# The layer work of the last two batches of a fused attention stage moved back by seven beats, the identity's splits forward by four

### What does this kernel compute?

```python
def reference(x, ctx_4096, g_xattn, g_ffn, ...):        # x: (8, 256, 1024) float32
    x = x + tanh(g_xattn[0]) * _L0_xattn_ref(_layernorm(x), ctx_4096, ...)
    x = x + tanh(g_ffn[0]) * einsum('bsd,ed->bse', _layernorm(x), identity)
    x = x + tanh(g_xattn[1]) * _L1_xattn_ref(_layernorm(x), ctx_4096, ctx_4096)
    x = x + tanh(g_ffn[1]) * _L1_ffn_ref(_layernorm(x), w_gate, w_up, w_down, ...)
    return x

def _L0_xattn_ref(x, source, ...):                      # the stage that the change touches
    q = conv1(x, to_q_w, to_q_b)
    k = conv1(source, to_k_w, to_k_b)
    v = k = einsum('bdm,mk->bdk', k, proj_k)
    scores = einsum('bdhn,bdhk->bhnk', heads(q), heads(k)) / DH ** 0.5
    msg = conv1(einsum('bhnk,bdhk->bdhn', softmax(scores), heads(v)), merge_w, merge_b)
    h = relu(batch_norm(conv1(concatenate([x, msg], axis=1), mlp_w1, mlp_b1)))
    return conv1(h, mlp_w2, mlp_b2)
```

### What does the change do?

`layer_beat` maps a beat to the beat whose layer work is done in it. Up to beat 8 of step 7 nothing changes; beats 8 to 14 of step 7 hold no layer work; from beat 15 of step 7 on, every beat holds the layer work that stood seven beats earlier. This concerns layer 1 of batches 6 and 7 and layer 2 of batches 6 and 7, on all four engines, with the message scaling, splits, residuals and stores that belong to them. The programs get one more step. The splits of the identity begin at beat 3 of step 8 instead of beat 7. The order of the pieces of layer work among themselves stays as it was.

```diff
--- before.py
+++ after.py
@@ -201,7 +201,7 @@
 
 
 
-        STEPS = range(-2, BATCH + 2)
+        STEPS = range(-2, BATCH + 3)
         AHEAD, CONSTS, SETUP = 4, 9, 0
         TURNS = (BEATS - AHEAD, BEATS - AHEAD + 1)
         here = lambda b: 0 <= b < BATCH
@@ -234,6 +234,16 @@
             m = k + AHEAD
             return (s + 1, m) if m < BEATS else (s + 2, m - BEATS)
 
+        LATE, LATE_FROM = 7, BEATS * (BATCH - 1) + BEATS // 2
+        def layer_beat(s, k):
+            at = BEATS * s + k
+            if at < LATE_FROM:
+                return s, k
+            return divmod(at - LATE, BEATS) if at >= LATE_FROM + LATE else (-BATCH, 0)
         lots = []
         for w, (src, dst) in enumerate(((ident_t, IT), (wg_t, WG), (wu_t, WU), (wd_t, WD))):
             n = N // src.shape[1]
@@ -246,7 +256,7 @@
 
         IT_LOTS, WG_LOTS, WU_LOTS, WD_LOTS = range(0, 8), range(8, 12), range(12, 16), range(16, 20)
         EARLY = (*WG_LOTS, *WD_LOTS, *WU_LOTS)
-        SPLITS = ((BATCH - 1, 2, EARLY), (BATCH, 7, (*IT_LOTS,)))
+        SPLITS = ((BATCH - 1, 2, EARLY), (BATCH, 3, (*IT_LOTS,)))
         staged = lambda i: STAGES[i % 4] if i < len(EARLY) else LAST_STAGES[i % 4]
         split_order = [n for _, _, of_step in SPLITS for n in of_step]
 
@@ -589,6 +599,16 @@
                 if part == 1:
                     last.then_inc(pw_full[i], 1)
 
+            def layers(s, k):
+                if k < 8:
+                    layer2(s - 2, k // 2, k % 2)
+                if k == 7:
+                    layer1(s - 1, 0, 0)
+                elif k >= 8:
+                    layer1(s - 1, k - 8, 1)
+                    if k < 15:
+                        layer1(s - 1, k - 7, 0)
             def beat(s, k):
                 scores(s, k)
                 maxima(*maxima_at(s, k))
@@ -607,16 +627,9 @@
                     key_top(s + 2)
                 elif k in (5, 6):
                     query(s + 2, k - 3)
-                if k < 8:
-                    layer2(s - 2, k // 2, k % 2)
+                layers(*layer_beat(s, k))
                 if k == 4:
                     query(s + 2, 1)
-                if k == 7:
-                    layer1(s - 1, 0, 0)
-                elif k >= 8:
-                    layer1(s - 1, k - 8, 1)
-                    if k < 15:
-                        layer1(s - 1, k - 7, 0)
                 if k in TURNS:
                     turn_maxima(s + 1, k - TURNS[0])
 
@@ -756,6 +769,14 @@
                 act.wait_ge(again_in[i % 4], 16 * (i // 4 + 1))
                 nc.scalar.activation(lots[n][2][0], lot_view(staged(i), n), ACT.Identity, scale=UP[:, w:w + 1]).then_inc(w_high, 1)
 
+            def layers(s, k):
+                if k in (6, 10):
+                    store(s - 2, k // 8)
+                if k >= 8:
+                    relu(s - 1, k - 8)
+                if k == 11:
+                    load_xr(s)
             def beat(s, k):
                 exponentials(s, k)
                 if k % 2:
@@ -767,14 +788,9 @@
                     source(s + 2)
                 if k in (3, 4, 5, 6):
                     query_high(s + 2, k - 3)
-                if k in (6, 10):
-                    store(s - 2, k // 8)
-                if k >= 8:
-                    relu(s - 1, k - 8)
+                layers(*layer_beat(s, k))
                 if k == 8:
                     load_x(s + 3)
-                elif k == 11:
-                    load_xr(s)
                 if k in TURNS:
                     turned_maxima(s + 1, k - TURNS[0])
                 if split_at(s, k) is not None:
@@ -1138,6 +1154,29 @@
                 dve.wait_ge(w_scale, 4)
                 nc.vector.reciprocal(UP[:], UNIT[:]).then_inc(w_scale, 1)
 
+            def layers(s, k):
+                if k in (2, 4, 6, 8):
+                    residual(s - 2, k // 2 - 1)
+                if k == 0:
+                    low_hidden(s - 2, 2 * HC - 1)
+                elif k == 1:
+                    norm_again(s - 1, 0)
+                elif k == 3:
+                    low_again(s - 1, 0)
+                    norm_again(s - 1, 1)
+                elif k == 4:
+                    low_again(s - 1, 1)
+                    invert(s - 1)
+                elif k == 6:
+                    scale(s - 1, 0)
+                elif k == 7:
+                    scale(s - 1, 1)
+                    low_messages(s - 1, 0)
+                elif k == 8:
+                    low_messages(s - 1, 1)
+                if k >= 9:
+                    low_hidden(s - 1, k - 9)
             def beat(s, k):
                 maxima(*maxima_at(s, k))
                 if k == BEATS - AHEAD - 1:
@@ -1146,43 +1185,23 @@
                     norm_apply(s + 2)
                 elif k == 1:
                     low_x(s + 2, 0)
-                    norm_again(s - 1, 0)
                 elif k == 2:
                     low_x(s + 2, 1)
-                    residual(s - 2, 0)
                     keys(s + 2)
-                elif k == 3:
-                    low_again(s - 1, 0)
-                    norm_again(s - 1, 1)
                 elif k == 4:
-                    residual(s - 2, 1)
                     key_parts(s + 2)
                     query_low(s + 2, 0)
-                    low_again(s - 1, 1)
-                    invert(s - 1)
                 elif k == 5:
                     query_low(s + 2, 1)
-                elif k == 6:
-                    residual(s - 2, 2)
-                    query_low(s + 2, 2)
-                    scale(s - 1, 0)
-                elif k == 7:
-                    query_low(s + 2, 3)
-                    scale(s - 1, 1)
-                    low_messages(s - 1, 0)
-                elif k == 8:
-                    residual(s - 2, 3)
-                    low_messages(s - 1, 1)
+                elif k in (6, 7):
+                    query_low(s + 2, k - 4)
                 elif k in (10, 11):
                     norm_stats(s + 3, k - 10)
                 elif k == 12:
                     norm_aggregate(s + 3)
                 elif k == 14 and s > SETUP:
                     batch_scales(s + 1)
-                if k >= 9:
-                    low_hidden(s - 1, k - 9)
-                elif k == 0:
-                    low_hidden(s - 2, 2 * HC - 1)
+                layers(*layer_beat(s, k))
                 if 0 <= k - LOT_BEAT < len(measured_in(s)):
                     lot_maximum(measured_in(s)[k - LOT_BEAT])
                 before = split_at(s, k - 1) if k else split_at(s - 1, BEATS - 1)
@@ -1298,9 +1317,7 @@
                     n = slice(half * HALF, (half + 1) * HALF)
                     nc.gpsimd.tensor_copy(HH[:, o, n], H[:, o, n]).then_inc(h_high, 1)
 
-            def beat(s, k):
-                if k in (0, 1):
-                    high_x(s + 2, k)
+            def layers(s, k):
                 if k in (1, 3):
                     high_xw(s - 1, k // 2)
                 elif k == 4:
@@ -1309,6 +1326,11 @@
                     high_messages(s - 1, k - 6)
                 elif k >= 8:
                     high_hidden(s - 1, k - 8)
+            def beat(s, k):
+                if k in (0, 1):
+                    high_x(s + 2, k)
+                layers(*layer_beat(s, k))
                 if k == 13:
                     root(s + 3)
                 measure = k - LOT_BEAT
@@ -1328,7 +1350,7 @@
                     for i in range(4):
                         fetch_again(len(EARLY) + i)
 
-            for s in range(BATCH + 2):
+            for s in range(BATCH + 3):
                 for k in range(BEATS):
                     if s == SETUP and k == 0:
                         for n in range(2):
```

### Where does the old version spend its time?

The page is one execution under the profiler, slowest core; times in us unless marked ns, Lnnn a source line. Parts: engine busy times, 40 slices in busy tenths (PEclk is TensorE's granted clock), DMA queues, the critical chain, the costliest instruction groups (busy, mean ns, idle before and its releaser), DMA issues. The chain is left out here.

```text
span 1291.2 us, 16429 instructions
## 1 busy us (share of the span) xinstructions
PE 1068.5 (83%) x5888; PEld 553.2 (43%) x5888; DVE 897.5 (70%) x1708; ACT 563.2 (44%) x814; POOL 322.6 (25%) x281
## 2 busy tenths in 40 slices
PE   3467876999989898898857557899999999999965
PEld 3134432443535353333222224555555555555532
DVE  5586588878877785675454534688888787888862
ACT  0114344554545454454643312455555544445441
POOL 3001012223322231222333200232223322223331
PEclk9678787998999899898969778999999999999988
DMA  6443444748475564542644341111211121122000
GB/s 193 129 139 105 123 141 128 220 133 263 123 232 187 161 176 94 153 131 75 203 155 167 99 183 46 58 66 66 78 70 65 66 82 66 65 79 86 34 17 33
DMA packets 77424, 151.56 MB, mean 117 GB/s; under 512 B 28768, under 2 KB 33504, under 8 KB 76320
## 3 DMA queue, kind: packets, MB, share of 16 engines
q1 hardware_dynamic: 59376, 95.71, 23.7%
q10 hardware_dynamic: 12096, 33.58, 7.7%
q0 software_dynamic: 5872, 21.24, 5.3%
HBM read 106.45 MB, written 44.04 MB: 117 GB/s over the span
## 5 line engine op out<-in xcount | busy, mean ns | idle before, releaser
L1055 DVE TENSOR_REDUCE NMAX<-pm 128x4 f32<-128x512 f32 x256 | 164.2, 684 | 97.1 <-PE pm L394 96.6
L720 ACT ACTIVATE PT<-ps,SCALE 128x512 f32<-128x512 f32 x256 | 161.0, 680 | 115.7 <-PE ps L394 112.7
L1478 PE MATMUL t_pa<-IT,t_XT 128*128 128x512 f16 x768 | 172.5, 381 | 1.5 <-DVE t_XT L1822 1.5
L394 PE MATMUL pm<-WU,IT 128*128 128x256 f16 x512 | 89.3, 292 | 61.2 <-DVE NMAX L1055 40.7
L394 PE MATMUL pw<-INV,W1MP 128*128 128x512 f16 x256 | 94.0, 409 | 49.1 <-DVE MSG L1086 49.1
L1731 POOL TENSOR_TENSOR t_RSTD<-t_VE,t_MHALF 128x1 f32<-128x1 f32 x48 | 33.8, 703 | 328.8 <-DVE t_VE L1776 328.8
L1478 PEld LDWEIGHTS t_pa<-IT,t_XT 128*128 128x128 f16 x768 | 75.4, 98 | 86.5 <-issue 2.0
L741 ACT ACTIVATE H<-pw,HBB,HSB 128x512 f32<-128x512 f32 x64 | 49.8, 778 | 129.1 <-PE pw L394 128.8
L394 PE MATMUL pw<-XW,W1P 128*128 128x512 f16 x384 | 99.5, 397 | 1.9 <-DVE XR L1103 1.9
L1646 ACT ACTIVATE t_XBF<-t_XB,t_NMR,t_RSTD 128x1024 bf16<-128x1024 f32 x16 | 19.8, 1240 | 170.8 <-DVE t_NMR L1780 170.8
L394 PEld LDWEIGHTS pm<-WU,IT 128*128 128x128 f16 x512 | 46.8, 101 | 110.6 <-issue 49.1
(11 more groups left out here) (262 smaller groups left out, 2098.4 us busy)
## 6 DMA issues: line engine op xcount, KB each, us to landing
head_messages<-MU SPq DMA_DIRECT2D x64, 256.0 KB, 3.2
WG<-in_ctx_t ACTq DMA_DIRECT2D x8, 1024.0 KB, 4.9
WD<-in_x ACTq DMA_DIRECT2D x8, 1024.0 KB, 6.5
q_parts<-WD SPq DMA_DIRECT2D x32, 256.0 KB, 2.8
IT<-q_parts SPq DMA_DIRECT2D x64, 128.0 KB, 3.1
XR<-in_x ACTq DMA_DIRECT2D x8, 1024.0 KB, 7.6
MSG<-head_messages SPq DMA_DIRECT2D x16, 512.0 KB
x<-XR ACTq DMA_DIRECT2D x16, 512.0 KB, 6.1
```

The costliest lines, as they stand in the source:

```text
L394: return nc.tensor.matmul(dst, l, r, start=first, stop=last, **kw)
L720: nc.scalar.activation(PT[:, g % 2, 2 * j + e, :], ps[e][:], ACT.Exp, scale=SCALE[:, b % 3:b % 3 + 1]).then_inc(ps_read[e], 1)
L1055: nc.vector.tensor_reduce(NMAX[:, t:t + 2, 2 * p:2 * p + 2], pm[i][:].rearrange("p (t e k) -> p t e k", t=2, k=LAND), AX_X, ALU.max, negat ...
L1478: return nc.tensor.matmul(dst, l, r, start=first, stop=last, **kw)
```

### How long did it take before?

| | |
|---|---|
| time, median of 3 runs | 1292.92 us (1291.0 to 1299.07) |
| the profiled execution | 1292.97 us, span 1291.2 us |
| PE (TensorE matmul) busy | 1068.5 us, 83% of the span |
| DVE (VectorE) busy | 897.5 us, 70% |
| ACT (ScalarE) busy | 563.2 us, 44% |
| POOL (GpSimd) busy | 322.6 us, 25% |
| TensorE idle for the messages' low part, from 600 to 800 us | 34.7 us in 2 waits, the longest 19.0 us |

### What did the forecast say?

The prediction took a chain through layer 1 and the inverse sums in steps 7 and 8, not any engine's total, as the bound. Its terms 7 + 4 - 4 gave 7 us slower: 1300 us, range 1287 to 1310.

### Faster or slower?

New time over old: 1.0136, so slower.

| | before | after |
|---|---|---|
| time, median of 4 runs | 1294.45 us (1291.0 to 1299.07) | 1311.8 us (1307.88 to 1317.65) |
| ratio, after to before | | 1.0136, 95% interval 1.0078 to 1.0193 |
| span of the profiled execution | 1291.2 us | 1313.5 us |

By the ratio the kernel became about 17.6 us slower.

What follows compares the result with a forecast made beforehand.

Steps and rivals of the forecast that it cites:

- a later end of layer 1 of batch 6: Steps 7 and 8, TensorE: layer 1 of batch 6 ends near 697 us instead of 689.73, about 7 us later.
- 4 for the identity's splits: VectorE, ahead of the inversion: three splits of the identity, 1.28 us each, add some 4 us.
- a shorter wait for the inverses: Identity's transfers move away from the wait for the inverses, 15.02 us, which may shorten it by about 4 us.
- only about one of the seven beats fits into the wait: Step 7, ScalarE's 14.28 us wait: only about one beat runs early, the rest start near 661 us.
- layer 1 restarts 16 us later: Step 7: layer 1 of batch 6 can restart only at about 676 us instead of 660.
- layer 2 and the second stage keep their lengths: After the inverses: layer 1 and layer 2 of batch 7 and the whole second stage keep their lengths.
- The strongest case for the other side: Step 7: beats 9 to 15 fit into the wait, kernel about 1281 us; chance of over 1% faster 0.11.

### Why was the prediction wrong?

The main cause of the measured slowdown of 17.6 us is waiting for pieces of the second stage's weights that stand ahead of work on the chain, at two places that are worth about 10 us each. The first: moved back by seven beats, layer 1 of batch 6 stands behind seven beats of scores, and six of these cannot run while its messages are awaited, since ScalarE splits a piece of the weights in most of them and the fetch of those pieces hangs on the same messages; layer 1 restarted 19.3 us later. With the last five of these pieces split behind the scores, and the identity's splits out of the way, the delayed kernel took 1293.59 us against 1296.88 us of the kernel before: the loss was gone. With those pieces left in their beats it took 1305.43 us, so they are worth 10.9 us by the ratios. The second is the meeting of the two parts of the change: the identity's splits, moved forward, met the second inversion (batch 7's inverse sums), moved back, on VectorE. Four of these splits put behind the inversion took 10.0 us from the change's time; the early splits without the delay changed nothing (1297.85 against 1296.88 us).

Point by point, against the prediction of 1300 us (1287 to 1310), where 1311.8 us was measured. Times "from the mark" are counted from VectorE's first write of `INV` for batch 6 in each execution (620.31 us before, 624.67 us after); the stretch runs from this mark to the second stage. The prediction said slower by 7 us, the sum of 7 for a later end of layer 1 of batch 6, 4 for the identity's splits and -4 for a shorter wait for the inverses; the stretch measured 11.4 + 12.0 - 7.6, and 1.1 for what follows, 16.9 us.

- That only about one of the seven beats fits into the wait, because the next piece needs VectorE's split behind the messages: right. The exponentials of one beat ran early, and ScalarE took up the next piece at 665.69 us, 41.0 us from the mark; the forecast had it near 661 us on the clock of the execution before, 40.7 us from its mark.
- That layer 1 restarts 16 us later: it was 19.3 us. The largest part of the difference is a second wait that the forecast left out: ScalarE stood another 2.66 us, until 670.65 us, for a piece that GpSimd could fetch only at 666.62 us. TensorE's clock adds less. In this kernel it was granted 0.62 of full speed on average from 648 to 684 us, a mixture of its two levels of 1.2 and 2.4 GHz, and a group of products of exponentials and values (`pv`) took 1.94 us, where one took 1.07 us ahead of the idle time; but ScalarE waited for TensorE only 0.40 us among these beats, and the last such group, right ahead of the restart, cost 0.9 us more at the lower level, an estimate from the two durations. TensorE's timeline in the kernel after, with a group at the higher level in its first line and the restart in its last; under it stands the window's row, with the granted clock as the third column from the end:
```profile
641.56 1.07 PE L404 MATMUL pv<-PT,VA 128*32 128x512 f32 x8
...
681.60 1.94 PE L404 MATMUL pv<-PT,VA 128*32 128x512 f32 x8
683.47 0.61 PE L404 MATMUL pw<-INV,W1MP 128*128 128x512 f16 x1
```

```profile
648.00:684.00 36.00, 15.09 (x48) 2.36 (x49) 18.22 (x14) 19.50 (x28) 7.43 (x7) 0.62 0.39 134
```

- That its end comes 7 us later: 11.4 us. The eight units ran closer together than before, 20.1 us from the first output to the last against 27.1 us, which gave most of the 7.9 us back; the forecast had given back 9.
- That the identity's splits on VectorE cost 4 us ahead of the inversion: 12.0 us. This is the step that failed: of the 9.9 us by which the sum fell short of the stretch, this term gives 8.0 and the end of layer 1 4.4, the wait for the inverses takes back 3.6, and 1.1 is left. The forecast counted the durations of three splits and took their pieces as landed. The last four pieces are fetched into buffers that VectorE has to free first; the one in question was issued at 706.45 us, beside 1 MB of messages issued at 705.55 us, and ScalarE got it at 718.99 us. VectorE stood 7.1 us for it with the inversion behind. Another 2.8 of the 12.0 us went by ahead of the first write of `INV` for batch 7, where two further splits stood in VectorE's program; the forecast did not count them.
- That the wait for the inverses shortens by 4 us, a figure put down without a sum: it was 7.6 us. In the kernel before, the pieces of the identity went first: from 695 to 700 us GpSimd's queue moved 1.53 MB and SyncE's 0.05 MB, so the messages' load, issued at 695.40 us, was still ahead of the small store of the inverses, which took 9 us to land. After, pieces and load had both ended by 724 us, the store went out at 730.38 us and landed in 1.5 us. How much of this is the pieces' move, which the forecast named, and how much the lateness of the inversion was not measured apart; with the last four splits put behind the inversion, which then ended 10.7 us earlier than in the change, the wait shortened by 4.9 us. That it gave back more than forecast is therefore in part a by-product of the failed step, and luck for the sum.
- That layer 2 and the second stage keep their lengths: within 1.1 us each.

The strongest case for the other side, that the beats do fit into the wait, is what the run with the pieces moved behind the scores came nearest to. In its trace the stretch was 6.2 us shorter than before; even so it ended with the kernel before, at 0.9982 of its time (0.9961 to 1.0004).

The landing times, as the DMA view lists them, median us in the last column; first the kernel after from 700 to 720 us:

```profile
PT<-in_ident_t POOLq DMA_DIRECT2D x4, 512.0 KB, 12.0
```

then the kernel before, from 690 to 735 us:

```profile
PT<-in_ident_t POOLq DMA_DIRECT2D x7, 512.0 KB, 4.6
inverse_sums<-SUMS SPq DMA_DIRECT2D x1, 64.0 KB, 9.0
```

and the kernel after from 690 to 735 us:

```profile
inverse_sums<-SUMS SPq DMA_DIRECT2D x1, 64.0 KB, 1.5
```

The pieces come from GpSimd's queue and the messages from SyncE's, and still the pieces were slow beside them: of the four from 700 to 720 us, the one issued 1.7 us ahead of the messages took 3.7 us, the three behind them 12.5, 12.3 and 11.7 us. By the Trainium skill, DMA: Bandwidth & Descriptors, section "Issuing engines are not separate DMA queues", transfers of all engines run on the same 16 DMA engines and interleave; the traces agree, with 11.7 to 12.5 us behind the messages against 5.3 us in the median for four pieces issued together just ahead of them in the kernel before.

### What carries over to other kernels?

Before moving work forward into a wait, follow each of its inputs back to its issue: here the filler needed buffers that were freed behind the very messages that were awaited, so it could not fill the wait and only stood ahead of the critical work. Two moves that cost nothing apart, or have a known price, can meet: the early splits alone were free, and beside the delayed inversion the last four of them cost 10.0 us, since VectorE works in program order and so the side work that stood ahead of the inversion became critical with it. A piece counted ahead of such an instruction is priced by when its transfer lands, not by its duration of 1.28 us.

### What did the runs show of the hardware that was not expected?

A store of 64 KB took 9.0 us to land when 1 MB of loads had been issued 7.2 us ahead of it on the same queue, behind GpSimd's pieces, and 1.5 us when that load had ended; with the last splits put behind the inversion, where it went out 14.9 us after the load, it took 4.1 us, and with the identity's fetch moved back, 12.1 us after the load, 5.5 us. By the Trainium skill, DMA: Bandwidth & Descriptors, section "Queues, rings and completion order", each DMA engine consumes the descriptors of one queue in ring order; the four landing times agree with that, though the pieces' share in them was not measured apart.

The busy share of the DMA engines did not tell what they moved. In the kernel after, from 700 to 704 us, with pieces of the identity alone under way, the 16 engines were 93% busy and moved 378 GB/s; from 712 to 718 us, with pieces and messages under way, they were 91% busy and moved 197 GB/s.
